# Triangles of the adjacency kept whole, in two rounded parts, in the last stage of a four-stage graph network

### What does this kernel compute?

```python
def _L3_gnn_ref(x, W, adj, bias):
    adj_0 = jnp.diag(jnp.diagonal(adj))
    adj_1 = jnp.triu(adj, k=1)
    adj_2 = jnp.tril(adj, k=-1)
    h = jnp.einsum('bjf,kfo->kbjo', x, W)
    out = jnp.einsum('ij,bjo->bio', adj_0, h[0]) + jnp.einsum('ij,bjo->bio', adj_1, h[1]) + jnp.einsum('ij,bjo->bio', adj_2, h[2])
    return out + bias[None, None, :]
...
x = _layernorm(x + _L3_gnn_ref(x, L3_gnn_W, adj, L3_gnn_bias), axis=-1)
```

### What was edited?

The triangles are cut out of the adjacency by GpSimd's affine select, tile by tile and at the full width that a tile needs (128 to 512 columns), and each is split into a rounded high part and a low part. The upper triangle's parts lie where the two parts of the whole adjacency lay, the lower one's in the buffer of the masked blocks (`ag`) and in memory that the mask of an earlier stage held (`Lh`, at the place of `maskb`). TensorE multiplies every tile in one width, so a triangle has four groups of three passes instead of seven.

```diff
+        with nc.sbuf_tensor("Lh", [P, NT, N], F32R) as Lh:
+            pass
         maskb = sb("maskb", [P, NT, N])
...
-        adj_high, adj_low = Qs
+        up_high, up_low = Qs
+        lo_high, lo_low = Lh, ag
         diag_tiles = tiles(19)
-        adj_blocks = ag[:, :, :].rearrange("p a (t d) -> p a t d", t=NT)
-        above, below = (slice(2 * n, 2 * n + 2) for n in range(2))
...
-        triangles = arena[:, 20, 0:2 * P].rearrange("p (a d) -> p a d", a=2)
+        triangle = [arena[:, 10 + p, :] for p in range(2)]
...
                     for t in reversed(range(NT)):
-                        if t > 0:
-                            three_passes(bank[2][:, 0:t * P], x % 2, t, adj_high[:, t, 0:t * P], adj_low[:, t, 0:t * P], t == NT - 1)
-                        ins = three_passes(bank[2][:, t * P:(t + 1) * P], x % 2, t, adj_blocks[:, 0, t, :], adj_blocks[:, 1, t, :], False)
+                        cut = slice(0, (t + 1) * P)
+                        ins = three_passes(bank[2][:, cut], x % 2, t, up_high[:, t, cut], up_low[:, t, cut], t == NT - 1)
                     ins.then_inc(s["e_up"], 1)
...
                     for t in range(NT):
-                        if t < NT - 1:
-                            three_passes(bank[3][:, (t + 1) * P:N], x % 2, t, adj_high[:, t, (t + 1) * P:N], adj_low[:, t, (t + 1) * P:N], t == 0)
-                        ins = three_passes(bank[3][:, t * P:(t + 1) * P], x % 2, t, adj_blocks[:, 2, t, :], adj_blocks[:, 3, t, :], False)
+                        cut = slice(t * P, N)
+                        ins = three_passes(bank[3][:, cut], x % 2, t, lo_high[:, t, cut], lo_low[:, t, cut], t == 0)
                     ins.then_inc(s["e_lo"], 1)
...
                 if n == 0:
                     pool.wait_ge(s["bn1_ready"], 1)
-                    for k, sign in enumerate((1, -1)):
-                        g.affine_select(out=triangles[:, k, :], in_=ones[:], compare_op=ALU.is_gt, fill=0.0, base=0,
-                                        pattern=[[-sign, P]], channel_multiplier=sign)
                     for t in range(NT):
                         made(g.affine_select(out=diag_tiles[:, t, :], in_=adjT[:, t, t * P:(t + 1) * P], compare_op=ALU.is_equal,
                                              fill=0.0, base=0, pattern=[[-1, P]], channel_multiplier=1))
                     for t in range(NT):
-                        made(g.tensor_copy(adj_high[:, t, :], adjT[:, t, :]))
-                    for t in range(NT):
-                        made(g.tensor_tensor(adj_low[:, t, :], adjT[:, t, :], adj_high[:, t, :].bitcast(F32), ALU.subtract))
-                    for k, place in enumerate((above, below)):
-                        for part, whole in enumerate((adj_high, adj_low)):
-                            for t in range(NT):
-                                ins = g.tensor_tensor(adj_blocks[:, place, t, :][:, part, :], whole[:, t, t * P:(t + 1) * P].bitcast(F32),
-                                                      triangles[:, k, :], ALU.mult)
+                        for k, (high, low, cut) in enumerate(((up_high, up_low, slice(0, (t + 1) * P)), (lo_high, lo_low, slice(t * P, N)))):
+                            w = cut.stop - cut.start
+                            made(g.affine_select(out=triangle[k][:, 0:w], in_=adjT[:, t, cut], compare_op=ALU.is_gt, fill=0.0,
+                                                 base=(0 if k else t * P), pattern=[[1 if k else -1, w]], channel_multiplier=-1 if k else 1))
+                            made(g.tensor_copy(high[:, t, cut], triangle[k][:, 0:w]))
+                            ins = g.tensor_tensor(low[:, t, cut], triangle[k][:, 0:w], high[:, t, cut].bitcast(F32), ALU.subtract)
                     ins.then_inc(s["split_ready"], 1)
```

### What does the profiler show before the change?

How to read it: one execution, slowest core, us unless ns; L and a number is a source line. 1 busy time by engine, 2 the same in 40 slices (tenths; PEclk the granted TensorE clock), 3 DMA queues, 4 the chain that set the end, 5 groups by cost and what they waited for, 6 DMA issues and landing times.

```text
span 1426.2 us, 24935 instructions
## 1 busy us (share of the span) xinstructions
PE 1253.1 (88%) x8321; PEld 952.3 (67%) x8321; DVE 950.0 (67%) x2838; ACT 898.7 (63%) x1770; POOL 315.5 (22%) x491
## 2 busy tenths in 40 slices
PE   7986878999999999999998758989998889769997
PEld 3663666666666666766666426787677668339997
DVE  4553567776767777666775536779787779565554
ACT  1330567767776776767777417777877668556663
POOL 0001022221222222122221211000000055525553
PEclk9996899999999999999999889999999989889999
DMA  8002222122222211222210000000000000000111
GB/s 231 19 1 62 60 76 59 50 53 53 60 66 66 55 49 50 52 59 66 59 47 14 1 7 0 1 0 1 1 1 1 1 1 1 1 0 16 31 31 45
DMA packets 47696, 51.63 MB, mean 36 GB/s; under 512 B 9031, under 2 KB 27646, under 8 KB 47614
## 3 DMA queue, kind: packets, MB, share of 16 engines
q1 hardware_dynamic: 46846, 49.54, 13.3%
q10 hardware_dynamic: 768, 1.05, 0.3%
HBM read 12.81 MB, written 4.19 MB: 12 GB/s over the span
## 4 chain that ended last, share of the span: by engine, by line
PE 64%; ACT 14%; DVE 13%; issue 5%; POOL 2%; SPq 1%; DMA 1%; DVEq 0%; ACTq 0%; POOLq 0%
PE bank L458 9%; PE bank L688 8%; PE bank L500 5%; PE bank L594 4%; PE bank L555 4%; ACT arena L945 3%; PE bank L821 3%; PE bank L574 3%; PE bank L711 2%; PE bank L665 2%; PE bank L712 2%; PE bank L713 2%; PE bank L785 2%; PE bank L786 2%; PE bank L784 2%
## 5 line engine op out<-in xcount | busy, mean ns | idle before, releaser
L458 PEld LDWEIGHTS bank<-ident,arena 128*128 128x128 f32 x1488 | 185.6, 146 | 136.3 <-issue 80.9
L458 PE MATMUL bank<-ident,arena 128*128 128x128 f32 x1488 | 232.3, 285 | 49.1 <-POOL arena L1575 9.2
L1237 DVE CUSTOM_DVE_ANT_0 arena<-bank,maskb 128x512 f32<-128x512 f32 x256 | 171.3, 684 | 99.1 <-PE bank L574 98.9
L886 ACT ACTIVATE arena<-arena,negmax 128x512 f32<-128x512 f32 x256 | 183.6, 717 | 56.6 <-DVE negmax L1237 55.7
L574 PE MATMUL bank<-Ks,Qs 128*128 128x512 f32 x256 | 141.3, 553 | 18.8 <-ACT arena L891 13.2
L945 ACT ACTIVATE arena<-bank,lbias 128x512 f32<-128x512 f32 (+1 forms) x252 | 142.2, 652 | 19.4 <-PE bank L723 12.1
L688 PE MATMUL bank<-adjT,arena 128*128 128x512 f32 x256 | 130.6, 610 | 14.5 <-DVE arena L1316 14.5
L711 PE MATMUL bank<-rounded,Qs 128*128 128x512 f32 (+1 forms) x252 | 96.5, 383 | 25.5 <-DVE ag L1326 25.5
L1504 POOL TENSOR_SCALAR vpe<-mv 128x4 f32<-128x4 f32 x64 | 16.9, 264 | 458.1 <-DVE mv L1185 458.1
L891 ACT ACTIVATE arena<-bank 128x512 f32<-128x512 f32 x128 | 76.3, 596 | 31.1 <-PE bank L458 31.1
L712 PE MATMUL bank<-ag,Qs 128*128 128x512 f32 (+1 forms) x252 | 93.3, 370 | 0.0
(11 more groups left out here) (293 smaller groups left out, 3045.3 us busy)
## 6 DMA issues: line engine op xcount, KB each, us to landing
Qs<-q_high SPq DMA_DIRECT2D x128, 64.0 KB, 2.0
Qs<-q_low SPq DMA_DIRECT2D x128, 64.0 KB, 2.0
Ks<-k_high SPq DMA_DIRECT2D x120, 64.0 KB, 2.0
Ks<-k_low SPq DMA_DIRECT2D x120, 64.0 KB, 2.0
arena<-in_x SPq DMA_DIRECT2D x16, 256.0 KB, 2.8
out<-arena SPq DMA_DIRECT2D x16, 256.0 KB, 2.3
arena<-in_adj SPq DMA_DIRECT2D x1, 1024.0 KB, 5.2
Ks<-k_high ACTq DMA_DIRECT2D x8, 64.0 KB, 2.0
```

Of the source, the lines that this page charges most:

```text
L458: ins = tr(dst[:, t * P:(t + 1) * P], src(t), ident[:])
L886: go(prob[n % 4], prob[n % 4], ACT.Exp, bias=negmax[p][:, n:n + 1], scale=-1.0, accum_out=sums[p][:, n:n + 1]).then_inc(s["probs_ready"], 1)
L1237: v.tensor_tensor_reduce(out=prob[n % 4], in0=bank[n % 4][:, :], in1=maskb[:, tasks[n][0], :], scale=1.0, scalar=3.0e38, op0=ALU.add, op1= ...
```

### How fast was the old version?

| what | before |
|---|---|
| time, median of 3 runs | 1426.05 us (1425.17 to 1431.98) |
| the profiled execution: its time, its span | 1427.93 us, 1426.2 us |
| TensorE busy, whole span | 1253.1 us (88%) |
| 1235 to 1280 us (the stage before): TensorE busy, granted clock | 33.36 of 45 us, 0.88 |
| 1300 to 1380 us (last stage): TensorE busy, granted clock | 80.00 of 80 us, 1.00 |
| 1300 to 1380 us: ScalarE, VectorE, GpSimd busy | 52.36, 44.72, 47.06 us |
| preparation of the copies on GpSimd (L1589 to L1601) | 1230.09 to 1246.80 us |
| last matmuls of the stage before, end of TensorE's part | near 1265 us |

### Did it help?

Change in run time: -1.3%.

| | before | after |
|---|---|---|
| time, median | 1425.61 us (4 runs) | 1410.19 us (4 runs, 1404.7 to 1411.79) |
| ratio after / before, 95% interval | | 0.9874 (0.9843 to 0.9906) |
| the profiled execution: time, span | 1427.93, 1426.2 us | 1410.37, 1408.7 us |
| first transposes of the last stage, start | 1270.15 us | 1270.60 us |
| first and last row of the weights' matmuls (L821, now L820; the last row holds two batches), start | 1291.53, 1411.98 us | 1290.34, 1394.41 us |

The 288 matmuls that are gone are 18 a batch. All of the gain lies in the last stage, which begins 0.45 us later than before and ends 17.5 us earlier.

The account below looks back on a forecast made before the run. TensorE was taken to set the last stage's pace, with a ScalarE and GpSimd loop almost as long; 6.5 us from some 11 loop-bound iterations plus 6.5 us from five others gave 13 us, so 1413 us, between 1405 and 1419.5.

Parts of the forecast that it names:

- TensorE sets the pace, and one 512-wide matmul for four of 128 saves 1.3 us a batch: Last stage, TensorE always busy at 8.67 us a batch: 0.23 against 0.44 us per pass, 20.5 us over 16 batches.
- The preparation on GpSimd stays off the path: Before the last stage: new preparation about as much work as the old, which ended at 1246.8 us; TensorE asks near 1265.
- A loop of ScalarE and GpSimd stands right behind TensorE and takes part of the gain: Last stage: second normalization releases GpSimd's bias addition, then root, first normalization, copy, rounding, next second normalization; almost as long as TensorE's period.
- That loop cannot go below about 8.1 us: Last stage: GpSimd waits only 0.52 us for VectorE in the loop, so the full pipeline gives back roughly 0.6 us a batch.
- The loop binds in some 11 iterations, which gain 0.6 us each instead of 1.3: Last stage: closed while both normalizations run, 6.5 us gained there; five other triangle iterations keep 1.3 us each, another 6.5 us.
- The clock could fall while TensorE waits: Last stage, strongest way to a slower kernel: mean clock 0.8 makes 7.4 us of work 9.2, about 1433 us; slower 0.03.

### Why was the prediction right, and about 3 us too careful?

The kernel went from 1425.6 to 1410.2 us (ratio 0.9874, interval 0.9843 to 0.9906); 1413 was forecast, between 1405 and 1419.5. The main cause of the gain is that TensorE, which set the pace of the last stage, issues 24 matmuls a batch for the two triangles instead of 42 over the same columns. With the new copies and the new preparation kept and only the diagonal blocks multiplied by themselves again, the kernel took 1428.6 us, a ratio of 1.000 (0.998 to 1.002) to the kernel before (15 runs, median 1426.8 us).

*TensorE sets the pace, and one 512-wide matmul for four of 128 saves 1.3 us a batch:* right. The spacing of the batches fell from 8.67 to 7.38 us, by 1.29. With only the upper triangle in wide matmuls it was 8.01 us, by 0.66. (0.23 against 0.44 us, for three passes and two triangles, is 1.26 us a batch and 20.2 us in all; the 20.5 that was forecast is 0.3 more, which changes nothing.)

*The preparation on GpSimd stays off the path:* right. It ended at 1246.95 us (the last row, below), where the old one ended at 1246.80, and TensorE asks for it near 1265.

```profile
1246.49 0.46 POOL L1596 TENSOR_TENSOR ag<-arena,Lh 128x128 fp32r<-128x128 f32 x1
```

*A loop of ScalarE and GpSimd stands right behind TensorE and takes part of the gain:* the mechanism was right. Second normalization, bias addition into a buffer that this normalization frees, root, first normalization, rounding, second normalization: with six buffers instead of four for the sum of batch and bias GpSimd's addition no longer waits, and TensorE's spacing stays at 7.38 us until the pipeline empties; with one of three passes left out, TensorE waits 1.33 us a batch and the spacing stays at 7.66 us.

*That loop cannot go below about 8.1 us:* this term was mis-sized; it measured 7.67 in the full pipeline. It had been taken as the period of before less the one visible wait, 8.67 less 0.52, with all other durations kept. But two of them hung on the same lateness. The first instruction of the root took 0.58 us before and takes 0.24 now, and the way from the start of the first normalization to that of the second took 2.75 us before (1342.63 to 1345.38), where ScalarE was held until GpSimd had the second root (at 1345.35), and 2.56 now (1344.99 to 1347.55). So 0.34 and 0.19 us went beside the 0.52; 0.05 came back, mainly as a gap ahead of the root. The rows of the kernel before show why the first instruction was long:

```profile
1343.42 0.24 POOL L1566 TENSOR_SCALAR negmax<-mv 128x4 f32<-128x4 f32 x1 [0.83 <-DVE mv L1390]
...
1348.53 0.38 DVE L1390 BATCH_NORM_AGGREGATE mv<-st 128x2 f32<-128x6 f32 x4
1348.82 0.66 DVE L1469 TENSOR_TENSOR k_low<-arena,k_high 128x512 fp32r<-128x512 f32 x1
1348.99 0.58 POOL L1566 TENSOR_SCALAR negmax<-mv 128x4 f32<-128x4 f32 x1 [0.52 <-DVE mv L1390]
```

GpSimd had waited for VectorE's moments, so it started when VectorE was already in its next instruction, a subtraction of two SBUF operands up to 1349.48, and ended at 1349.57. The second root of a batch (1343.42) had waited for VectorE too, but VectorE then stood idle, and it took 0.24 us: so it is VectorE's next instruction and not the wait that makes it long. After the change the first root starts while VectorE still aggregates, and takes 0.24 us. The Trainium skill ("SBUF — State Buffer", section "Who interferes with whom") says that a VectorE instruction with two SBUF inputs contends with a GpSimd instruction that reads SBUF; the trace agrees, with 0.58 against 0.24 us.

The changed kernel shows the two terms go one after the other. Its first normalizations start at 1298.11, 1306.33, 1314.26, 1321.96 and 1329.63 us, so the rounds of the loop took 8.22, 7.93, 7.70 and 7.67 us. The first round was as long as the forecast had it (8.22 against 8.1); in the second the root's first instruction is down to 0.24 us, and in the third the way between the two normalizations to 2.56 (1314.26 to 1316.82).

```profile
1304.04 0.56 POOL L1565 TENSOR_SCALAR negmax<-mv 128x4 f32<-128x4 f32 x1
...
1312.30 0.24 POOL L1565 TENSOR_SCALAR negmax<-mv 128x4 f32<-128x4 f32 x1
```

*The loop binds in some 11 iterations, which gain 0.6 us each instead of 1.3:* wrong in kind too. TensorE ran ahead and kept its own 7.38 us until about 1349 us; only the last full batches, and the one after them, had the loop's 7.66. The loop cost 1.62 us, by the stretch from the first to the last group of the weights' matmuls with six buffers for the sum (102.45 us) against four (104.07).

The sum of the profiled executions: 16 batches of 1.29 us are 20.6. Lost are 1.6 to the loop; 0.9 in the first two batches (from the first transposes to the first group of the weights' matmuls it was 21.38 us before and is 19.74 now, 1.64 less instead of 2.57), where 0.60 is a wait of TensorE for ScalarE's copy of a triangle's result; and 0.5 that the stage began later. That makes 17.6, and the spans differ by 17.5 (the medians of all runs by 15.4). The forecast had taken 7.5 us off the whole saving for the loop. The loop took 1.6, and 1.4 went where nothing had been forecast; that these two errors run against each other is luck, and part of why 1413 came so near.

*The clock could fall while TensorE waits:* it did not. The granted clock of the changed kernel was 1.00 between 1300 and 1402 us, and 1.00 between 1300 and 1380 us even with a pass left out, where TensorE was busy 67.3 of 80 us.

```profile
1300.00:1340.00 40.00, 34.54 (x266) 32.88 (x265) 27.81 (x114) 28.52 (x65) 24.85 (x48) 1.00 0.12 34
1340.00:1380.00 40.00, 32.78 (x247) 31.11 (x248) 26.12 (x102) 28.62 (x66) 23.68 (x47) 1.00 0.12 34
```

(Windows of the kernel with a pass left out: stretch, then busy us of TensorE, its weight loads, VectorE, ScalarE and GpSimd, granted clock, DMA share, GB/s.)

### What carries over to other kernels?

Count what a row of matmuls costs by the distance from start to start at each width: here 128 columns cost nearly as much as 256, so joining narrow blocks to wide ones saves time over the same columns. When a second loop stands close behind the engine that sets the pace, work out its length from durations as they are without the lateness, not by taking the one visible wait from the period; and ask how far the first engine is ahead: here a loop that is 4% longer caught it only some 50 us after it had closed (1302.67 to about 1350 us). Once the loop has caught it, further work taken from that engine comes back as a wait (some 1.26 us less a batch, 20 in all, took 3.4 us off the last stage of 138.1), and another buffer is what opens the loop.

### What did the runs show of the hardware?

- Starts of fp32r matmuls with a new weight tile each lay, inside a row of one width, mostly 0.11 us apart at 128 columns, 0.11 to 0.13 at 256, and 0.22 to 0.24 at 512, at a granted clock of 1.00. At a change of width they shift: 0.06 to 0.07 us to the next start for the first 128-wide one after wider ones, 0.29 to 0.34 for the first 512-wide one. The Trainium skill ("TensorE: Matmul & The Clock Gate", section "Back-to-back issue gap") says that both the weight load and the matmul set this spacing, and gives about 81 ns for 128 columns and 131 ns for 512; the trace agrees that it is not the columns alone, and has larger figures, which decide here.
- GpSimd's bias addition takes 1.27 to 1.29 us by itself; in the kernel with one triangle split it took 1.84 us when it started within 0.02 us of a VectorE subtraction of two SBUF operands (timeline of that kernel):

```profile
1341.87 1.84 POOL L1610 TENSOR_TENSOR arena<-arena 128x512 f32<-128x512 f32 x1 [1.83 <-ACT arena L987]
1341.89 0.66 DVE L1472 TENSOR_TENSOR k_low<-arena,k_high 128x512 fp32r<-128x512 f32 x1
```

VectorE can be the one that is held, too: a subtraction that started 0.35 us after a bias addition took 1.49 us (changed kernel, at 1303.02) instead of 0.66.
